# Nine groups quantised without a written quotient, in a gated cross-attention and feed-forward block

### What is the reference?

```python
def _quant_dequant_fp8(x):              # per row and block of 128
    amax = max(|block|)
    scale = maximum(amax, 1e-4) / 448
    q = (block / scale).astype(float8_e4m3fn)
    return q * scale
...
x = x + tanh(g_xattn) * xattn(layernorm(x), ctx)
X, W0, W1 quantised;  D = gelu(X @ W0.T + bias0), cast to bf16, quantised
x = x + tanh(g_ffn) * (D @ W1.T + bias1)
```

### What was edited?

For nine groups (`DIRECT`: 5, 6, 8, 11, 15, 19, 22, 23, 24) no quotient is written. VectorE inverts the maxima and scales them twice (`gains`); ScalarE writes `big` from the source with a scale for each block, in 128-column operations; VectorE writes `tt` as source x gain - `big`, also in 128-column operations, for the whole group. The other 16 groups keep the quotient, and GpSimd does all of their subtraction; groups 13 and 21 were halved before. The quotient of group 7 moves to GpSimd. The order of the first-product jobs, their slots, the filler products and the place of the last additions change too.

```diff
-POOL_Z = (1, 2)
+POOL_Z = (1, 2, 7)
...
     JOBS = [(i, c, w) for c, w in COLS[:2] for i in (0, 1)]
-    JOBS += [(i, c, w) for c, w in COLS[2:] for i in (0, 1)]
-    JOBS += [(i, c, w) for c, w in COLS for i in (2, 3)]
+    JOBS += [(i, c, w) for c, w in COLS[:2] for i in (2, 3)]
+    JOBS += [(i, c, w) for r in (0, 2) for c, w in COLS[2:] for i in (r, r + 1)]
...
-    slots = list(range(XG[0] + 1, D0 + 1))
-    jobs_at = {g: [n for n in range(len(JOBS)) if n * len(slots) // len(JOBS) == g - slots[0]] for g in slots}
+    per_slot = (3, 2, 2, 1, 2, 1, 1, 1, 1, 1, 1)
+    jobs_at = {XG[1] + k: list(range(sum(per_slot[:k]), sum(per_slot[:k + 1]))) for k in range(len(per_slot))}
...
-    ON_DVE = XG + [g for g in range(XG[1] + 2, LAST) if groups[g][3] == QW and (g - XG[1]) % 8 != 3] + list(range(LAST, G))
-    SLICES = [(0 if g >= LAST else 1) if g in ON_DVE else 2 for g in range(G)]
+    DIRECT = XG + [g for g in range(XG[1] + 2, LAST) if groups[g][3] == QW and (g - XG[1]) % 4 in (1, 2)] + list(range(LAST, G))
+    SLICES = [0 if g in DIRECT else 2 for g in range(G)]
...
-    FILL = {1: 6, 2: 10, 3: 6, 4: 5}
+    FILL = {1: 6, 2: 10, 3: 6, 4: 7, 5: 2}
...
-    SECOND_AT = {D0 + 2 * i + 4: i for i in range(TT) if D0 + 2 * i + 4 <= G}
+    SECOND_AT = {D0 + 2 * i + 6: i for i in range(TT) if D0 + 2 * i + 6 < G}
...
             for g in range(XG[0], G):
+                if g == POOL_Z[-1]:
+                    divide(g)
                 diagonals(g)
                 subtract(g)
...
+            def gains(g):
+                n = groups[g][3]
+                dve.wait_ge(dve_step, at_inv[g])
+                dve.tensor_scalar(big_gain[:, g % AMS, 0:n], inv[:, g % AMS, 0:n], FP8_MAX * BIG, None, ALU.mult)
+                dve.tensor_scalar(gain[:, g % AMS, 0:n], inv[:, g % AMS, 0:n], FP8_MAX, None,
+                                  ALU.mult).then_inc(gain_ready, 1)
...
             def subtract(g):
-                dve.wait_ge(big_ready, g + 1)
-                c = sum(w for _, _, _, w in units[g][:SLICES[g]])
-                for _, _, _, w in units[g][SLICES[g]:]:
-                    cols = slice(c * P, (c + w) * P)
-                    dve.tensor_tensor(tt[:, g % BUFS, cols], ZZ[g % len(ZZ)][:, cols], big[:, g % BUFS, cols],
-                                      ALU.subtract).then_inc(t_dve, 1)
-                    c += w
+                dve.wait_ge(gain_ready, DIRECT.index(g) + 1)
+                c = 0
+                for j, (_, _, _, w) in enumerate(units[g]):
+                    dve.wait_ge(big_unit, direct_units[g] + j + 1)
+                    for _ in range(w):
+                        cols = slice(c * P, (c + 1) * P)
+                        ins = dve.scalar_tensor_tensor(out=tt[:, g % BUFS, cols], in0=source(g)[:, cols],
+                                                       scalar=gain[:, g % AMS, c:c + 1], in1=big[:, g % BUFS, cols],
+                                                       op0=ALU.mult, op1=ALU.subtract)
+                        c += 1
+                    ins.then_inc(t_dve, 1)
...
-            for g in range(XG[1], G):
+            for g in range(ahead, G):
                 if g + 3 < G:
                     amax(g + 3)
                 if g + 2 < G:
                     invert(g + 2)
-                if g + 1 < G:
+                if g + 1 in SECOND_Z:
                     divide(g + 1)
                 if g + 3 < G:
                     floor_amax(g + 3)
-                if g in ON_DVE:
+                if g + 2 in DIRECT:
+                    gains(g + 2)
+                if g > ahead and g in DIRECT:
                     subtract(g)
...
             def large(g):
                 n = groups[g][3] * P
+                if g in DIRECT:
+                    act.wait_ge(gain_ready, DIRECT.index(g) + 1)
+                    wait_big_free(act, g)
+                    c = 0
+                    for _, _, _, w in units[g]:
+                        for _ in range(w):
+                            cols = slice(c * P, (c + 1) * P)
+                            ins = act.activation(big[:, g % BUFS, cols], source(g)[:, cols], ACT.Copy,
+                                                 scale=big_gain[:, g % AMS, c:c + 1])
+                            c += 1
+                        ins.then_inc(big_unit, 1)
+                    return
...
             large(6)
             move(5)
-            for g in range(XG[1], G + 1):
+            large(7)
+            move(6)
+            for g in range(XG[1] + 1, G + 1):
```

More of the change, by code:

```diff
@@ L81, in gated_ffn @@
     JOBS = [(i, c, w) for c, w in COLS[:2] for i in (0, 1)]
-    JOBS += [(i, c, w) for c, w in COLS[2:] for i in (0, 1)]
-    JOBS += [(i, c, w) for c, w in COLS for i in (2, 3)]
+    JOBS += [(i, c, w) for c, w in COLS[:2] for i in (2, 3)]
+    JOBS += [(i, c, w) for r in (0, 2) for c, w in COLS[2:] for i in (r, r + 1)]
     unit_at = {u[0:2] if u[0] in ("w0", "x") else u: first_unit[g] + j for g in range(G) for j, u in enumerate(units[g])}
-    slots = list(range(XG[0] + 1, D0 + 1))
-    jobs_at = {g: [n for n in range(len(JOBS)) if n * len(slots) // len(JOBS) == g - slots[0]] for g in slots}
+    per_slot = (3, 2, 2, 1, 2, 1, 1, 1, 1, 1, 1)
+    jobs_at = {XG[1] + k: list(range(sum(per_slot[:k]), sum(per_slot[:k + 1]))) for k in range(len(per_slot))}
+    assert sum(per_slot) == len(JOBS) and max(jobs_at) <= D0
     LAST = G - 3
-    ON_DVE = XG + [g for g in range(XG[1] + 2, LAST) if groups[g][3] == QW and (g - XG[1]) % 8 != 3] + list(range(LAST, G))
-    SLICES = [(0 if g >= LAST else 1) if g in ON_DVE else 2 for g in range(G)]
-    dve_before = [sum(len(units[k]) - SLICES[k] for k in ON_DVE if k < g) for g in range(G)]
+    DIRECT = XG + [g for g in range(XG[1] + 2, LAST) if groups[g][3] == QW and (g - XG[1]) % 4 in (1, 2)] + list(range(LAST, G))
+    SLICES = [0 if g in DIRECT else 2 for g in range(G)]
+    direct_units = [sum(len(units[k]) for k in DIRECT if k < g) for g in range(G + 1)]
+    SECOND_Z = [g for g in range(G) if g not in DIRECT]
     FILL_FIRST = 8
     FILL_ATT = 4
-    FILL = {1: 6, 2: 10, 3: 6, 4: 5}
+    FILL = {1: 6, 2: 10, 3: 6, 4: 7, 5: 2}
     BIAS_AT = XG[0] - 1
-    SECOND_AT = {D0 + 2 * i + 4: i for i in range(TT) if D0 + 2 * i + 4 <= G}
+    SECOND_AT = {D0 + 2 * i + 6: i for i in range(TT) if D0 + 2 * i + 6 < G}
     MORE_BANKS = first_unit[D0 + 2]
@@ L153, in gated_ffn @@
         qp = sb("qp", [P, len(POOL_Z), QW], F32)
+        inv = sb("inv", [P, AMS, QW], F32)
+        gain = sb("gain", [P, AMS, QW], F32)
+        big_gain = sb("big_gain", [P, AMS, QW], F32)
         zz = sb("zz", [P, YBUFS, QW * P], F32)
@@ L220, in gated_ffn @@
         z_ready = sem("z_ready")
+        gain_ready = sem("gain_ready")
+        big_unit = sem("big_unit")
         zp_ready = sem("zp_ready")
@@ L326, in subtract @@
                 if SLICES[g]:
-                    pool.wait_ge(big_ready, g + 1)
+                    pool.wait_ge(big_ready, SECOND_Z.index(g) + 1)
                 c = 0
@@ L338, in divide @@
                 k = POOL_Z.index(g)
-                pool.wait_ge(scale_ready, g + 1)
+                pool.wait_ge(scale_ready, SECOND_Z.index(g) + 1)
                 pool.tensor_scalar(qp[:, k, 0:n], qp[:, k, 0:n], FP8_MAX, None, ALU.mult).then_inc(qp_step, 1)
@@ L441, in floor_amax @@
                                   ALU.max, ALU.mult).then_inc(amax_ready, 1)
+            at_inv = {}
             def invert(g):
@@ L445, in invert @@
                 dve.wait_ge(amax_ready, g + 1)
-                dst = qp[:, POOL_Z.index(g), 0:n] if g in POOL_Z else qr[:, g % AMS, 0:n]
-                dve.reciprocal(dst, amf[:, g % AMS, 0:n]).then_inc(scale_ready, 1)
+                if g in DIRECT:
+                    at_inv[g] = mark(dve.reciprocal(inv[:, g % AMS, 0:n], amf[:, g % AMS, 0:n]))
+                elif g in POOL_Z:
+                    dve.reciprocal(qp[:, POOL_Z.index(g), 0:n], amf[:, g % AMS, 0:n]).then_inc(scale_ready, 1)
+                else:
+                    dve.reciprocal(qr[:, g % AMS, 0:n], amf[:, g % AMS, 0:n]).then_inc(scale_ready, 1)
+            def gains(g):
[4 more added lines that the diff above has]
+                                  ALU.mult).then_inc(gain_ready, 1)
             def divide(g):
                 n = groups[g][3]
-                dve.wait_ge(scale_ready, g + 1)
+                dve.wait_ge(scale_ready, SECOND_Z.index(g) + 1)
                 if YBUFS <= g < len(ZZ):
@@ L580, in _ @@
             invert(XG[0])
-            divide(XG[0])
+            gains(XG[0])
             amax(XG[1])
             floor_amax(XG[1])
+            floor_amax(XG[1] + 1)
             invert(XG[1])
-            floor_amax(XG[1] + 1)
-            divide(XG[1])
             invert(XG[1] + 1)
+            gains(XG[1])
             subtract(XG[0])
-            amax(XG[1] + 2)
-            floor_amax(XG[1] + 2)
-            for g in range(XG[1], G):
+            subtract(XG[1])
+            ahead = XG[1] + 2
+            amax(ahead)
```

(22 more changed lines are left out.)

### Where does the old version spend its time?

How to read it: one execution, slowest core, us unless ns; L and a number is a source line. 1 busy time by engine, 2 the same in 40 slices (tenths; PEclk the granted TensorE clock), 3 DMA queues, 4 the chain that set the end, 5 groups by cost and what they waited for, 6 DMA issues and landing times.

```text
span 99.6 us, 1803 instructions
## 1 busy us (share of the span) xinstructions
PE 81.5 (82%) x599; PEld 54.2 (54%) x602; DVE 86.7 (87%) x182; ACT 71.5 (72%) x116; POOL 71.9 (72%) x77
## 2 busy tenths in 40 slices
PE   0009999999999964449989989999989999999950
PEld 0004654344566613347666666666558887878730
DVE  0499999999987999999999999999958999999321
ACT  5006999999996986246999799599889676864320
POOL 6143508999999737629999999999999999910000
PEclk9999999999999999555999999999999999999997
DMA  2999999950000000000000000000000000001703
GB/s 42 330 380 313 358 385 354 407 225 0 7 0 0 0 0 0 7 0 0 0 3 0 3 0 7 0 0 0 0 0 3 7 0 0 0 0 47 266 10 105
DMA packets 5001, 8.12 MB, mean 81 GB/s; under 512 B 382, under 2 KB 2559, under 8 KB 4992
## 3 DMA queue, kind: packets, MB, share of 16 engines
q1 hardware_dynamic: 4992, 8.00, 22.9%
HBM read 6.95 MB, written 1.05 MB: 80 GB/s over the span
## 4 chain that ended last, share of the span: by engine, by line
POOL 32%; PE 23%; DVE 21%; issue 11%; ACT 5%; DMA 4%; SPq 0%; DVEq 0%; POOLq 0%; ACTq 0%
POOL tt L331 21%; POOL diag L321 11%; PE abank L848 7%; PE ebank L848 7%; DVE stats L377 5%; DMA xs<-in_x 4%; DVE xs L386 3%; PE tbank L808 3%; DVE sbank L431 2%; ACT cq L618 2%; PE tbank L809 2%; DVE cs L458 2%; ACT xb L646 2%; DVE zz L458 1%; PE fbank L808 1%
## 5 line engine op out<-in xcount | busy, mean ns | idle before, releaser
L321 POOL TENSOR_SCALAR_AFFINE_SELECT diag<-amf 128x1024 bf16<-128x1024 f32 (+1 forms) x25 | 26.7, 1071 | 7.7 <-DVE amf L440 7.7
L331 POOL TENSOR_TENSOR tt<-zz,big 128x512 f16<-128x512 f32 (+1 forms) x23 | 25.6, 1130 | 6.9 <-ACT big L657 6.8
L808 PE MATMUL tbank<-diag,tt 128*128 128x128 bf16 x166 | 22.9, 228 | 6.9 <-DVE tt L468 3.1
L808 PEld LDWEIGHTS tbank<-diag,tt 128*128 128x128 f16 x166 | 16.6, 102 | 13.4 <-issue 6.3
L657 ACT ACTIVATE big<-zz 128x1024 f16<-128x1024 f32 (+1 forms) x15 | 14.9, 992 | 11.2 <-DVE zz L458 11.1
L809 PE MATMUL tbank<-diag,big 128*128 128x128 bf16 x166 | 22.8, 228 | 0.0
L431 DVE TENSOR_REDUCE sbank<-w0s 128x8 f32<-128x1024 bf16 (+1 forms) x15 | 17.0, 1142 | 5.1 <-DMA w0s<-in_L_ffn_W 3.6
L809 PEld LDWEIGHTS tbank<-diag,big 128*128 128x128 f16 x166 | 17.0, 102 | 0.6 <-issue 0.3
L331 POOL TENSOR_TENSOR tt<-cs,big 128x512 f16<-128x512 f32 (+1 forms) x13 | 14.7, 1153 | 0.0
L657 ACT ACTIVATE big<-cs 128x1024 f16<-128x1024 f32 (+1 forms) x10 | 10.0, 998 | 3.5 <-DVE cs L458 3.5
L831 PE MATMUL fbank<-w0t,xt 128*128 128x512 f32 x32 | 10.4, 460 | 0.0
(11 more groups left out here) (105 smaller groups left out, 150.0 us busy)
## 6 DMA issues: line engine op xcount, KB each, us to landing
cs<-in_ctx SPq DMA_DIRECT2D x4, 512.0 KB, 6.1
w0s<-in_L_ffn_W SPq DMA_DIRECT2D x7, 256.0 KB, 7.7
w1s<-in_L_ffn_W SPq DMA_DIRECT2D x4, 448.0 KB, 9.0
xs<-in_x SPq DMA_DIRECT2D x2, 512.0 KB, 4.5
out<-xs SPq DMA_DIRECT2D x3, 256.0 KB, 2.5
out<-xs SPq DMA_DIRECT2D x2, 128.0 KB, 1.8
b1b<-in_L_ffn_bias SPq DMA_DIRECT2D x1, 128.0 KB, 7.4
prow<-in_L_xattn_x_scale SPq DMA_DIRECT2D x2, 0.0 KB
```

The source lines that it names most:

```text
L321: pool.affine_select(out=diag[:, g % BUFS, 0:n, :], in_=src, compare_op=ALU.is_equal, fill=0.0, base=0, pattern=[[0, n], [-1, P]], channel ...
L331: pool.tensor_tensor(tt[:, g % BUFS, cols], ZZ[g % len(ZZ)][:, cols], big[:, g % BUFS, cols], ALU.subtract).then_inc(t_pool, 1)
L808: pe.matmul(dst, tt[:, q, cols], diag[:, q, c0 + c, :], start=True, stop=False)
```

### How long did it take before?

| | before |
|---|---|
| time, median of 3 runs (us) | 101.11 (101.09 to 101.25) |
| time of the profiled execution (us) | 101.35 |
| its span (us) | 99.6 |
| TensorE busy | 81.5 us, 82% |
| VectorE busy | 86.7 us, 87% |
| ScalarE busy | 71.5 us, 72% |
| GpSimd busy | 71.9 us, 72% |
| mean granted TensorE clock | 0.958 |
| chain of waits by engine | POOL 32%, PE 23%, DVE 21%, issue 11% |

### What did the forecast say?

It took full VectorE and GpSimd, and before that a serial chain at the head starving TensorE, as the bounds. First job 3 to 4 us earlier, the middle following: 101.1 - 3.6 = 97.5 us, range 95.2 to 100.6.

### Faster or slower?

The edit cost 19.8% of the run time.

| | before | after |
|---|---|---|
| time, median (us) | 101.16 (101.09 to 101.25) | 120.95 (120.89 to 122.15) |
| ratio to before | | 1.198 (95%: 1.191 to 1.206) |
| profiled execution (us) | 101.35 | 121.00 |
| its span (us) | 99.6 | 119.3 |
| VectorE busy (us) | 86.7 | 98.9 |

A forecast was written before the change was run, and what follows sets the result against it.

The forecast's parts named there:

- a 128-column subtraction on VectorE: Short VectorE operations of a direct group: about 0.26 us each, less back to back, so 1.6 to 2.1 us for eight.
- the mean of 922 ns: Half subtraction on VectorE before the change: taken as a cost of 0.92 us that each direct group saves.
- the 1.26 us at which the prediction priced a half subtraction on GpSimd: Half subtraction on GpSimd before the change: 1.26 us, which each direct group takes off that engine.
- The jobs come earlier and denser: Head: copy no longer waits for the quotient, scaling and subtracting overlap by block; first job 3 to 4 us earlier.
- the first job 3 to 4 us earlier: Head of the serial chain for the two activation groups: TensorE's first job was to start 3 to 4 us earlier.
- VectorE sheds 3 to 5 us: VectorE over all groups: loses quotients and half subtractions, gains short operations; about 3 to 5 us less work in all.
- expected 2.5: GpSimd's work: sheds six half subtractions, 7.5 us, and takes on two halves and a quotient, some 5 us.
- The way to the other side that was named: ScalarE becomes the limit, four middle groups each add 1 us to its queue; time near 102.5 us; slower given 0.15.
- 8 us fuller: ScalarE over nine groups: eight blocks at about 0.25 us, 2.0 us in place of 1.05, so 8 us more.

### Why was the prediction wrong?

It said 97.5 us, with 95.2 to 100.6; the time was 120.95, slower by 20%.

**The main cause was not in the sum: VectorE's new short operations waited for GpSimd.** The prediction priced a 128-column subtraction on VectorE by its length, at 0.26 us, and put at nothing what it shares with GpSimd. That step failed. Alone the price nearly held: eight ran in 2.23 us, 0.28 each. But the new subtraction reads two operands from SBUF, and one that starts while GpSimd works ends 0.14 to 0.16 us after GpSimd's instruction: 13 of the 68 took 0.75 to 2.06 us in place of 0.34. Such a wait is a hold. Cutting an operation into eight gives eight chances to be held, one for each GpSimd instruction while those follow each other. The 68 subtractions were busy 28.3 us (13.9 + 7.6 + 6.8) and, in a run without holds, 18.7 us; the nine scalings, whose input had moved from PSUM to SBUF, 5.8 us against some 1.4. That is 14 us of VectorE. With the inverses in PSUM, and the subtractions reading zeros in PSUM in place of the large part (which that kernel leaves out of them), the kernel took 111.44 us, ratio 1.102 instead of 1.198: about half of the loss. With the inverses alone in PSUM the ratio was 1.180, 1.8 points less.

The warning was in the trace of before. Its half subtractions on VectorE, with their shortest, median and longest in ns:

```profile
L468 DVE TENSOR_TENSOR tt<-zz,big x7: 670/955/1303, 38.1 to 85.4; 128x512 f16<-128x512 f32 x6, 128x256 f16<-128x256 f32 x1
L468 DVE TENSOR_TENSOR tt<-cs,big x7: 414/680/1019, 48.1 to 89.9; 128x512 f16<-128x512 f32 x6, 128x256 f16<-128x256 f32 x1
```

Of the twelve of 512 columns seven were held by a GpSimd instruction and took 0.91 to 1.25 us; the other five took 0.67 to 0.68. I read the mean of 922 ns as the cost; it was the sign of holds. GpSimd paid as well: seven of its instructions that began while such a subtraction ran took 1.54 to 1.61 us, where others of the same shapes in that stretch took 1.08 to 1.18. So the 1.26 us at which the prediction priced a half subtraction on GpSimd has a wait in it too.

**"The jobs come earlier and denser" turned against the kernel.** The prediction put the first job 3 to 4 us earlier. Before it began at 44.4 us; after at 45.2; without holds at 42.5, so 1.9 us were there, and the holds took them. Then the denser schedule stalled. The quotient of group 9 had moved behind the subtraction of group 8 in VectorE's queue, ScalarE's copy waited for it, the moves behind the copy waited too, and TensorE stood and came back at a low clock (0.55 granted in the run without holds). With no holds and this quotient written before that subtraction the time fell from 111.44 to 106.16 us, ratio 1.043. These two, the holds and the place of this quotient, are 15.5 of the 19.8 points. The new order of the jobs counted too while the holds were there: with the old order put back alone the ratio was 1.144 instead of 1.198. I read the queues for their sums and not for who stands behind whom.

**"VectorE sheds 3 to 5 us" was mis-sized.** Busy time rose from 86.7 to 98.9 us; without holds it was 85.7. The short subtractions and scalings eat nearly all that the quotients and halves gave back. GpSimd shed 4.9 us, expected 2.5, which did not help: it waited 20.6 us for ScalarE's copies, 6.8 before.

**The way to the other side that was named was not the one.** ScalarE was to become the limit, 8 us fuller: it became 11.6 us fuller (eight blocks took 2.43 us, not 2.0). Yet with copies 512 wide and ScalarE 8.6 us lighter the ratio was 1.194, the same as the changed kernel's 1.198 within the noise. The blocks count only behind the holds: without holds and with the old order of the jobs, wide copies moved the ratio from 1.085 to 1.046. The Trainium skill, "VectorE: DVE Perf Modes", section "The TRN2 errata — SBUF-src ops pay a fixed extra latency per instruction", gives 350 cycles for a ScalarE copy of 128 elements; at the 1.2 GHz of its table that is an estimate of 0.29 us. Eight blocks in a row took 0.30 us each here (2.43 / 8), in agreement, though the row of a single block is 0.39 us long on average, since the rows overlap.

**What stays open.** The parts do not add up: the old order of the jobs was worth 5.5 points with the holds and 1.8 without them, and the early quotient 5.9 points alone after the holds but 1.7 once the old order of the jobs and the wide copies were in as well. With all four undone (the holds, the order of the jobs, the blocks, the late quotient) the ratio is 1.029. No run isolates that rest; the moved quotient of group 7, the two groups given wholly to GpSimd, the filler products and the later place of the last additions were not tried. Nor was the subtraction with its true operand in PSUM: the runs without holds read zeros there.

### What carries over to other kernels?

Before an operation is cut into short ones on VectorE, look at where its operands lie and at what GpSimd does meanwhile: with two operands in SBUF each piece can wait out a whole GpSimd instruction (0.75 to 2.06 us here in place of 0.34), and a mean well above the shortest instance of the same shape was the trace's sign of it. Reading one operand from PSUM took the holds away here: no subtraction was over 0.35 us. And when an engine's program is reordered, follow one group through the queues: an instruction moved behind a wait delays all that stands behind its readers.

### What was not expected of the hardware?

A VectorE scaling of 128 x 8 numbers from SBUF to SBUF was held by GpSimd like a large operation: 155 to 1,087 ns in the changed kernel, 149 to 166 ns with its input in PSUM, with GpSimd as busy (67.0 and 67.3 us). The scaling right behind it, of the same input, took 0.16 us each time: behind a held one it starts in the last 0.1 us of GpSimd's instruction and ends 0.10 us after it.
